# Moving a loop's stores to another engine's DMA queue, and three copies into one DMA

### What is the reference?

```
for b in range(8):                       # x[b]: 128 x 512
    x0 = x[b]
    x1 = x0 + x0 @ base_w.T + base_b + (x0 @ lora_A[i_b].T) @ lora_B[i_b].T   # rank 16
    x2 = x1 + x1 @ w1[j_b].T
    x3 = x2 + x2 @ w2[k_b].T
    y  = x3 + x3 @ w3.T + b3 + coeff[b] * (x3 @ (2 * mask[b] - 1))
    out[b] = y
```

### What was edited?

ScalarE issues the stores of sequences 0 to 4, in each round after the last two sign chunks of sequence t - 2. SyncE keeps the stores of the last three sequences. The second factor's three DMAs become one, whose source is read three times; its semaphore counts 16 in place of 48.

```diff
 # SyncE
-                for q in range(3):
-                    sp.dma_start(b_raw[b % 2][q * Q:(q + 1) * Q],
-                                 lora_b[bass.ds(i, 1)].rearrange("a (p k) r -> (a p) k r", k=KB)).then_inc(b_ld[b % 2], 16)
+                src = lora_b[bass.ds(i, 1)].rearrange("a (p k) r -> a p (k r)", k=KB).broadcast_to([3, Q, KB * R])
+                sp.dma_start(b_raw[b % 2][:].rearrange("p k r -> p (k r)"), src).then_inc(b_ld[b % 2], 16)
...
                 load_w1(t + 1)
-                store_y(t - 3)
             load_w2(LAST)
             load_mask(LAST - 1)
-            store_y(LAST - 3)
 # ScalarE
+            def store_y(b):
+                act.wait_ge(y_ok, b + 1)
+                act.dma_start(out[b], y_n[b % 2][:]).then_inc(y_st[b % 2], 16)
...
                 signs(t - 2, [2, 3])
+                store_y(t - 3)
                 w2_round(t - 1, 0)
 # VectorE
-                dve.wait_ge(b_ld[b % 2], 3 * 16 * (b // 2 + 1))
+                dve.wait_ge(b_ld[b % 2], 16 * (b // 2 + 1))
```

### Where does the old version spend its time?

One profiled execution on the slowest core, in us unless ns is written; L12 is line 12 of the kernel. 1 busy time (PEld: TensorE's weight loads), 2 busy tenths in 40 slices (PEclk: granted clock), 3 DMA queues, 4 the chain that ended last, 5 costly groups with the idle time before them and its releaser, 6 DMA issues.

```text
span 157.8 us, 2442 instructions
## 1 busy us (share of the span) xinstructions
PE 141.7 (90%) x700; PEld 107.1 (68%) x700; DVE 106.8 (68%) x176; ACT 95.4 (60%) x148; POOL 71.1 (45%) x48
## 2 busy tenths in 40 slices
PE   6599999999968829999997999999979999998893
PEld 6478868777832617857886588668965887684571
DVE  0460675699568599669646998597478994898721
ACT  3453855475496677667837757975566488557310
POOL 5423030085353943994380308980910369705000
PEclk9955999999999995999999999999999999999999
DMA  5888699999969999999999999999999981010011
GB/s 167 256 256 276 218 193 261 240 256 303 181 231 224 185 186 214 219 372 297 188 313 172 252 199 284 386 225 232 255 219 246 276 299 69 17 49 0 0 69 68
DMA packets 34035, 32.94 MB, mean 209 GB/s; under 512 B 2214, under 2 KB 27814, under 8 KB 32998
## 3 DMA queue, kind: packets, MB, share of 16 engines
q1 hardware_dynamic: 33808, 32.51, 87.3%
q0 software_dynamic: 144, 0.27, 0.8%
q10 hardware_dynamic: 70, 0.00, 0.0%
HBM read 30.68 MB, written 2.10 MB: 208 GB/s over the span
## 4 chain that ended last, share of the span: by engine, by line
PE 71%; DVE 12%; ACT 5%; issue 5%; DMA 3%; POOL 2%; SPq 1%; ACTq 0%; DVEq 0%; POOLq 0%
PE ps L850 12%; PE ps L780 12%; PE ps L773 8%; PE ps L774 8%; PE ps L775 8%; PE ps_xt L735 7%; DMA base_raw<-_L_cond_base_weight_dram 3%; PE ps_wt L719 2%; DVE x_lo L552 2%; DVE w_t L561 2%; PE ps_wt L729 2%; PE ps_lora L788 2%; DVE w_lo L581 2%; DVE m L611 2%; PE ps_lora L787 2%
## 5 line engine op out<-in xcount | busy, mean ns | idle before, releaser
L356 POOL TENSOR_TENSOR w_lo<-w_t,w_hi 128x1024 fp32r<-128x1024 f32 x22 | 52.0, 2387 | 33.1 <-ACT w_hi L418 33.0
L850 PE MATMUL ps<-m,x_t 128*128 128x512 f32 x56 | 26.9, 605 | 2.6 <-DVE m L611 2.1
L368 POOL TENSOR_TENSOR b_stack<-b_t,b_stack 32x512 fp32r<-32x512 f32 x8 | 12.4, 1556 | 35.1 <-ACT b_stack L442 35.1
L552 DVE TENSOR_TENSOR x_lo<-ps_xt,x_hi 128x512 fp32r<-128x512 f32 x24 | 16.3, 688 | 17.2 <-ACT x_hi L407 17.1
L418 ACT ACTIVATE w_hi<-w_t 128x1024 fp32r<-128x1024 f32 x24 | 24.3, 1047 | 3.5 <-DVE w_t L561 3.5
L611 DVE TENSOR_TENSOR m<-ps_wt,w_t 128x512 f32<-128x512 f32 x32 | 21.1, 666 | 2.0 <-ACT ps_wt L459 1.9
L561 DVE STREAM_TRANSPOSE w_t<-w_own 128x512 f32<-128x512 f32 x32 | 20.5, 678 | 0.0
L735 PEld LDWEIGHTS ps_xt<-ident,x_n 128*128 128x128 f32 x128 | 16.3, 161 | 6.0 <-issue 3.9
L735 PE MATMUL ps_xt<-ident,x_n 128*128 128x128 f32 x128 | 20.2, 285 | 0.1
L850 PEld LDWEIGHTS ps<-m,x_t 128*128 128x128 f32 x56 | 9.7, 190 | 12.9 <-issue 8.3
L407 ACT ACTIVATE x_hi<-ps_xt 128x512 fp32r<-128x512 f32 x24 | 14.1, 596 | 5.6 <-PE ps_xt L735 5.4
(11 more groups left out here) (100 smaller groups left out, 242.7 us busy)
## 6 DMA issues: line engine op xcount, KB each, us to landing
w_own<-in_L_cond_weight_dram SPq DMA_DIRECT2D x48, 256.0 KB, 7.8
base_raw<-in_L_cond_weight_dram SPq DMA_DIRECT2D x16, 256.0 KB, 9.3
mask_own<-in_mask_Bx4096x_ik_dram SPq DMA_DIRECT2D x4, 1024.0 KB, 9.8
w_raw<-in_mask_Bx4096x_ik_dram SPq DMA_DIRECT2D x4, 1024.0 KB, 8.3
x_n<-in_x_dram SPq DMA_DIRECT2D x8, 256.0 KB, 8.1
out_dram<-y_n SPq DMA_DIRECT2D x7, 256.0 KB, 8.8
base_raw<-_L_cond_base_weight_dram SPq DMA_DIRECT2D x4, 256.0 KB, 5.0
w_raw<-in_L_cond_W_dram SPq DMA_DIRECT2D x4, 256.0 KB, 6.1
```

Of the source, the lines that this page charges most:

```text
L356: nc.gpsimd.tensor_tensor(lo[:, a:e], t_[:, a:e], hi[:, a:e].bitcast(F32), ALU.subtract).then_inc(lo_ok, 1)
L552: nc.vector.tensor_tensor(xl(l, b)[:], xt_bank(l)[:], xh(l, b)[:].bitcast(F32), ALU.subtract).then_inc(x_lo_ok[l], 1)
L850: last = nc.tensor.matmul(layer3_bank(b), x3_t[b % 2][:, c], m3[b % 2][:, c], start=(c == 0), stop=(c == C - 1))
```

### What were the times without the change?

| What | Value |
|---|---|
| Median of 3 runs | 160.5 us (159.43 to 161.56) |
| Profiled execution | 159.92 us, span 157.8 us, mean granted clock 0.968 |
| TensorE (PE) busy | 141.7 us, 90% |
| VectorE (DVE) busy | 106.8 us, 68% |
| ScalarE (ACT) busy | 95.4 us, 60% |
| Chain that ended last | PE 71%, DVE 12%, ACT 5%, issue 5%, DMA 3% |
| SyncE's DMA queue (q1) | 32.51 MB, 87.3% of 16 engines' span |

### What happened to the run time?

Slower: a run takes 5.6% more time than it did.

The kernel after the change takes 169.78 us (168.34 to 171.32, 4 runs) against 160.31 us (159.43 to 161.56, 4 runs) before: a ratio of 1.0555, 95% interval [1.0443, 1.0666]. Ratios and intervals here are of the mean times of the fast runs alone, those within 1.5% of the fastest of their kernel, so they differ a little from ratios of the medians beside them. The profiled execution took 169.5 us with a span of 167.5 us and a mean granted clock of 0.949.

A forecast was written before the change was run, and what follows sets the result against it. The prediction took TensorE, busy for 81.84 of 84.00 us from 58 to 142 us, to set the end. It summed 160.5 - 0.3 (load wait) + 0 (ScalarE's issues) = 160.2 us, range 158.2 to 161.7 us.

The forecast's parts named there:

- the bytes stay the same: SyncE's queue: equal bytes, so a full queue is mostly waited for at the next load; 0.3 us gained of 1.15 us wait.
- That TensorE sets the end: Loop from 58 to 142 us: TensorE, busy for 81.84 of 84.00 us, sets the end; SyncE only keeps operands ahead.
- The 0.97 DMA share: Loop from 58 to 142 us: DMA engines busy for 0.97, yet loads leave almost no wait, one of 1.15 us.
- The saving in SyncE's issues: SyncE's queue: two of three adapter issues go, some 0.86 of 1.29 us for each sequence.
- The outcome for the stores: Five stores moved from SyncE to ScalarE: their wait costs nothing, issue delays are absorbed, nearly nothing lies on the path.
- an idle wait of 1.28 us: ScalarE, idle until the adapter's product comes: 1.28 us absorbs the some 0.43 us each store issue delays the weight rounds.
- The forecast way to a slower kernel: Store issue blocks ScalarE 4.66 us, about 3.4 us unabsorbed in each of two rounds: 167 us; slower by over 2%: 0.05.

### Why was the prediction wrong?

**The main cause.** The forecast was 160.2 us, with a range from 158.2 to 161.7 us; the kernel took 169.78 us. The second factor's one DMA counts its three copies outermost, and a DMA so shaped runs on 3 of the 16 DMA engines. Each of these gets 32 KB for every sequence, where an even spread gives 6 KB. With that DMA put alone into the old kernel the time was 170.21 us (166.61 to 171.87), against 160.25 us; with the whole change kept, but the 32 rows counted outermost and the copies inside, it was 159.1 us. Between 169.78 and 159.1 us stands only the order in which this one DMA counts, and with it the partition that each copy lands in. That it is 3 engines is counted from the profile's page: 34035 packets fell to 33675 at equal bytes, which is 24 DMAs with 16 completion packets (384) against 8 with 3 (24), and with the rows outermost the count was 33779, that is 8 times 16 in their place. The 16 are shown too: before the change SyncE's queue held 129 DMAs and 2064 packets of 4 B, 16 for each. The packets in flight agree: at most 4 of the second factor's rows at once in the loop, where it had been up to 16.

The Trainium skill's page "DMA: Bandwidth & Descriptors", section "Rules for kernel authors", says that "a leading zero-stride broadcast of c copies" confines the whole DMA to at most c engines. The trace agrees, by the 360 packets that are missing.

**The step that failed: "the bytes stay the same".** The prediction argued that with equal bytes a full queue would only be waited for at the next load, and that what came earlier would be loads that were in time already. It gave the merged DMA's own transfer no term at all. The bytes did stay at 32.94 MB, but not on the same engines. As an estimate from the profile's bytes, an even share is 32.94 / 16 = 2.06 MB for each engine, and 8 times 26 KB (0.21 MB) more on three of them is some 10%. Before the change the DMA share was already 0.97 on the mean from 58 to 142 us, and 1.12 from 80 to 120 us. A load that is spread over all engines is complete only when its part on those three is, so they can hold back every weight and mask behind. This link is argued, as the trace does not name the engine of a packet, but its two ends are measured. Between 80 and 120 us the DMA share fell from 1.12 to 0.90 and the rate from 255 to 207 GB/s, with 3.8 us in which at most 4 packets were in flight, where before there had been none. And at the same place in the loop four weight loads took 7.58 us to issue where they had taken 4.05 us.

**That TensorE sets the end.** The prediction rested on TensorE being busy for 81.84 of 84.00 us in the loop. That held only while the loads stayed ahead. After the change TensorE had 33% of the chain that ended last, in place of 71%. Waits for masks and weights rose from 1.2 us to 18.9 us (7.9 + 7.6 + 3.4); not all of it reached the end, and TensorE's idle time rose by 7.0 us and its busy time by 2.7 us, which together are the 9.7 us by which the span grew. The busy time rose with a lower clock (0.949 on the mean in place of 0.968): from 42 to 46 us TensorE was busy for only 1.45 of 4 us, and from 46 to 52 us the granted clock was 0.50, its level of 1.2 GHz. The clock is not the main loss, though: with the merged DMA alone, in a profiled run of 166.61 us, TensorE was busy for 140.2 of 164.7 us, less than before the change, and its idle time was 24.5 us in place of 16.1 us. The 0.97 DMA share was noted in the prediction and passed over because the waits were small; small waits did not mean that the loads had much reserve.

**The saving in SyncE's issues was mis-sized too.** Counting two of three equal issues as gone, the prediction took 0.86 us of 1.29 us off SyncE for each sequence. The single DMA took 0.82 us to issue, so 0.47 us was saved, and the queue took back far more: 3.5 us in the four weight loads above.

**The outcome for the stores was right, by a shorter way.** The prediction said that moving them to ScalarE costs and brings almost nothing. With the stores moved alone the kernel took 159.47 us, a ratio of 0.9947 with an interval of [0.9895, 1.0]. It expected each issue to delay the weight rounds behind it by some 0.43 us, which an idle wait of 1.28 us would absorb. There was no such delay: each issue took 0.34 to 0.39 us of ScalarE's queue, beside a sign chunk that ran at the same time, and the weight rounds started 0.72 us after that chunk did, as before. The forecast way to a slower kernel, ScalarE blocked for 4.66 us by a full queue as SyncE had been, did not happen; that ScalarE's queue held nothing but its own stores in the loop is the likely reason, and was not tested. The kernel was slower for another reason than the one named.

**What stays open.** With only half of the factor in a 3-engine DMA, and the other half in three DMAs, the kernel took 165.85 us against 159.63 us (ratio 1.0369 [1.0295, 1.0443]), about two thirds of the loss. The 3 engines then carried as many rows in that DMA, of half the size. A fixed cost of each such DMA would have left the whole loss, and a cost by bytes half of it, which the interval just reaches; how the cost divides between rows and bytes stays open.

### What carries over to other kernels?

Look at the outermost count of a DMA before merging several into one: a broadcast of a few copies placed outermost can put the whole transfer on as many engines, and where the DMA share is already high, as it was here with 0.97, other loads then come late. Keep the separate DMAs, or put the rows outside and the copies inside; but then each copy lands in another partition, and the instructions that read it have to follow. In this profile the signs were issues that took longer while the mean DMA share fell at equal bytes, and a count of small packets that fell by more (360) than the 16 DMAs taken out account for at 16 completion packets each (256).

### What did the runs show that was not expected?

- One DMA of 96 KB in each of eight sequences, 0.8 of 32.94 MB, decided between 169.78 and 159.1 us by the order in which it counts.
- The completion packets on the page tell how many engines a DMA ran on: 34035, 33779 and 33675 packets in all, with the second factor of each sequence in three DMAs on 16 engines each, in one on 16, and in one on 3.
- Issuing the same 96 KB took 1.29 us as three DMAs, 0.60 us as one with 32 rows outermost, and 0.82 us as one with three copies outermost.
